# A gated cross-attention block: the softmax denominators by reciprocal and multiply in quarters, and one desk piece two steps earlier

## The chip, the core and the metric

The kernel runs on one core of a Trainium2 chip. The metric is device time of one execution in microseconds (us). Before: 1598.71 us, the median of three runs (1596.83 to 1600.61). One more execution was recorded by the hardware profiler; every duration below is from that one.

## What is computed

```python
x = x + tanh(g_xattn) * xattn(layernorm(x), ctx, ctx)      # x (1, 2048, 256), ctx (1, 1601, 256)
x = x + tanh(g_ffn)   * ffn(layernorm(x))

def xattn(q, k, v):                      # 16 heads of 64
    Q, K, V = q @ Wq, k @ Wk, v @ Wv
    A = softmax(Q @ K.T / sqrt(64))      # 2048 x 1601 a head
    return concat(A @ V) @ Wo

def ffn(x):                              # 256 -> 768 -> 256, activations rounded to 16 bits,
    x = act_qdq(x)                       # weights to 4 bits in blocks of 32
    up, gate = act_qdq(x @ Wup), act_qdq(x @ Wgate)
    gate = act_qdq(gate * qdq_u16(sigmoid(gate)))
    return act_qdq(gate * up) @ Wdown
```

## The kernel before

All operands are float32. The attention works on 8 pairs of heads. A pair (a *window* in the code) has 4 chunks of 512 queries, and a chunk has 13 steps, one for each tile of 128 keys (the last has 65). Step t of a chunk does the following on the five engines, all in one fixed order written out by hand; each engine runs its own list, and semaphores tie them together.

- TensorE (PE): the score products of the step for both heads (128 keys x 2 x 512 queries, into one of two PSUM buffers `sc`); then some *units* (below); then, at some steps, one *desk piece*; more units; then the value products of the step before, summed in the PSUM bank `ob`. The first unit of a step stands between the score products of the two heads, the second behind them, the desk piece behind the second, and the other units behind the piece (`AHEAD`).
- ScalarE (ACT): the exponential of the scores into a ring of 4 SBUF buffers, then the copies of the desk piece.
- VectorE (DVE) and GpSimd (POOL): the sum of the exponentials over the key tiles, `psum_p`, of 1024 columns; DVE adds the first 256 columns (L737, L741), POOL the other 768 (L453, L457). An exponential waits until the add that read its ring buffer four steps ago is done.
- DVE also takes the maxima. A *unit* is a product of 128 queries with some 400 keys into one of two halves of the PSUM tensor `mb`, and a maximum over it on DVE (L719). 32 units give the softmax shift of a chunk; they are done one chunk ahead. `UNITS_AT` says how many stand in each step: 2, 4, 4, 0, 1, 3, 2, 2, 4, 3, 2, 2, 3. A unit on PE waits until DVE has taken the maximum of the unit two before it.

The *desk* is one PSUM bank that small jobs share in a fixed order, one after the other (`desk_full`, `desk_free`). In a chunk: at step 1 D, the product of `psum_p` with ones, which gives the denominators of the chunk before, the same 64 rows for each head; at steps 4, 8 and 12 a piece of the next pair's K, Q or V (`PREP_AT`; in chunks 0 to 3 these are K0 K1 K2, K3 Q0 Q1, Q2 Q3 V0, V1 V2 V3; K3 and V3 are short); at steps 5 and 9 the output products Oa and Ob of the chunk before; at step 11 T, the turn of the shifts. A K or Q piece is copied by ACT into `stage` and from there in four instructions into its high halves; POOL makes the low halves in two (`split_low`, L473), behind its add of that step; ACT fills `stage` again when POOL is done. Pair 0 has its own order (`FIRST`), in which Q2 and Q3 of pair 0 stand at the first two places, and the last pair has one in which there are no K, Q and V pieces but eight pieces W0 to W7 (`TURNED_AT`, counted in steps of the pair): FFN weights that PE turns, ACT copies and DVE subtracts (L758). In the last pair DVE also quantises the FFN weights at steps in `WEIGHTS_AT` and starts the second layer norm at steps in `LAYERNORM_AT`.

The denominators before the change: DVE turns the desk in blocks of 32 (L765), which gives each partition 16 different values, takes their reciprocal (L768), turns them back into the desk, repeated over 32 columns (L770), all at step 2; at step 3 it multiplies the desk into the chunk's output `o_sb` (L776), which ACT had copied from `ob`, and frees the desk. `o_sb` goes into Oa and Ob. At the very end the last chunk's D, Oa and Ob run with nothing else beside them.

Of the kernel before, what the change touches and what calls it, by code (L numbers as in the profile page):

```python
# [49 lines left out]
N_DN = 3  # L50
W_STEPS = 12
WEIGHTS_AT = [i for i in range(1, STEPS) if i % TT not in (2, 9)][:2 * W_STEPS]
TURNED_AT = [39, 43, 45, 46, 47, 49, 50, 51]
LAYERNORM_AT = [36, 37, 40, 44, 48, 50]
ACT_ROUNDS = [0, 1, 3, 4]
POOL_TILES = [1, 3]
# [10 lines left out]
BEFORE_M = ["K0", "K1", "K2", "K3", "Q0"]  # L67
WITHIN_M = {5: "Q1", 11: "V0", 17: "V1", 23: "V2", 29: "V3"}
PROLOGUE = BEFORE_M + [WITHIN_M[n] for n in sorted(WITHIN_M)] + ["T0"]
D_AT, OA_AT, OB_AT, T_AT, PREP_AT = 1, 5, 9, 11, (4, 8, 12)  # L70
FULL = {}
for _c in range(CHUNKS):
    _d = "3'" if _c == 0 else str(_c - 1)
# [14 lines left out]

AHEAD = (2, 6, 2)
EARLY = sum(UNITS_AT[-LEAD:])  # L90
NORMALISE_AT = {2: 0, 3: 1}
BLOCKS = CHUNK // 32

def desk_order(first=False, last=False):
# [45 lines left out]
def gated_block(nc, x, ctx, g_xattn, g_ffn, wq, wk, wv, wo, w_gate, w_up, w_down, out):  # L141
    whole = ExitStack()
    with whole:
        def sem(name):
            return whole.enter_context(nc.semaphore(name))
# [34 lines left out]
        def sb(name, shape, dt=F32):  # L180
            return att.enter_context(nc.sbuf_tensor(name, shape, dt))
# [14 lines left out]
        ctxT = sb("ctxT", [P, KT, TE])  # L196
        psum_p = sb("psum_p", [P, 2 * CHUNK])
        o_sb = sb("o_sb", [P, 2, CHUNK])
        den_turned = sb("den_turned", [P, BLOCKS, 32])
        den_inv = sb("den_inv", [P, BLOCKS])  # L200
        stage = sb("stage", [P, CHUNK])
        w_qkv = [sb(f"w_{n}", [P, KT, P]) for n in "qkv"]
        w_o = sb("w_o", [P, M])
# [65 lines left out]
        hi_ready, lo_ready, zeroed = sem("hi_ready"), sem("lo_ready"), sem("zeroed")  # L269
        max_full, max_free, nm_ready = sem("max_full"), sem("max_free"), sem("nm_ready")  # L270
        sc_full, exp_done, pv_done = sem("sc_full"), sem("exp_done"), sem("pv_done")
        add_a, add_b, den_step = sem("add_a"), sem("add_b"), sem("den_step")
        o_copied = sem("o_copied")
        wf_in, w_step = [sem(f"wf_in{n}") for n in range(3)], sem("w_step")
        ln_stats = sem("ln_stats")
        lane_max = sem("lane_max")
# [239 lines left out]
        def _(act):  # L516
# [7 lines left out]
            def desk_piece(p, name, b):  # L524
# [40 lines left out]
                if k == "T":  # L565
                    act.wait_ge(desk_full, desk_before(p, name) + 1)
                    if not (isinstance(p, int) and p == -1):
                        act.wait_ge(shift_in, p * (32 * CHUNKS) + 32 * (n or CHUNKS))
                    nc.scalar.activation(nmT[:, :], bank[0:2 * TOK // CHUNKS, 0:P], ACT.Copy).then_inc(desk_free, 1)

            act.wait_ge(consts, 1)
# [46 lines left out]
            with act.Fori(0, PAIRS // 2 - 1) as n:  # L619
                window(1 + 2 * n, 1)  # L620
                window(2 + 2 * n, 0)
            window(PAIRS - 1, 1, last=True)

            act.wait_ge(stats, 2 * TOK)
# [52 lines left out]
        def _(dve):  # L678
# [78 lines left out]
                    dve.wait_ge(w_split, n + 1)  # L757
                    nc.vector.tensor_tensor(lo, desk[:, 0:w], hi.bitcast(F32), ALU.subtract).then_inc(desk_free, 1)  # L758

            def normalise(done, half, p, name):  # L760

                o = o_sb[:, int(name[1]) % 2, :]
                if half == 0:
                    dve.wait_ge(desk_full, desk_before(p, name) + 1)
                    nc.vector.transpose(den_turned[:, :, :].rearrange("p b i -> p (b i)"), desk[:, :])\  # L765
                      .then_inc(den_step, 1)
                    dve.wait_ge(den_step, done * 3 + 1)
                    nc.vector.reciprocal(den_inv[:, :], den_turned[:, :, 0]).then_inc(den_step, 1)  # L768
                    dve.wait_ge(den_step, done * 3 + 2)
                    nc.vector.transpose(desk[:, :].rearrange("p (b i) -> p b i", i=32),  # L770
                                        den_inv[:, :].unsqueeze(2).broadcast_to([P, BLOCKS, 32]))\
                      .then_inc(den_step, 1)
                else:
                    dve.wait_ge(den_step, done * 3 + 3)
                    dve.wait_ge(o_copied, done + 1)
                    nc.vector.tensor_tensor(o, desk[:, :], o, ALU.mult).then_inc(desk_free, 1)  # L776

            def quantise_weights(step):

# [38 lines left out]
            def window(p, b, first=False, last=False):  # L818
                for i in range(STEPS):
                    c, t = i // TT, i % TT  # L820
                    units, chunk = units_at(i, last)
                    for n in units[:AHEAD[2]]:
                        unit_max(p * CHUNKS + chunk, n, False)
                    if i:
                        add(p, i - 1)
                    if t in NORMALISE_AT and not (first and c == 0):
                        normalise(p * CHUNKS + (c - 1), NORMALISE_AT[t], p, "D3'" if c == 0 else f"D{c - 1}")
                    for n in units[AHEAD[2]:]:
                        unit_max(p * CHUNKS + chunk, n, False)
                    name = desk_order(first, last).get(i)  # L830
                    if name:
                        desk_piece(p, name, 1 - b)
                    if last and i in WEIGHTS_AT:
                        quantise_weights(WEIGHTS_AT.index(i))
                    if last and i in LAYERNORM_AT:
                        half = LAYERNORM_AT.index(i)
                        second_layernorm(range(2 * half, 2 * half + 2), p, f"Ob{half // 2}")
                add(p, STEPS - 1)
# [4 lines left out]
                window(1 + 2 * n, 1)  # L843
                window(2 + 2 * n, 0)
            window(PAIRS - 1, 1, last=True)
            for half in range(2):
                normalise(PAIRS * CHUNKS - 1, half, PAIRS, "D3'")
            for name in OUT3:
                desk_piece(PAIRS, name, 0)
                if name[0] == "O":  # L850
# [124 lines left out]
        def _(pe):  # L975
# [22 lines left out]
            def desk_piece(p, name, b):  # L998
# [17 lines left out]
                if k == "O":  # L1016
                    n = int(name[2])
                    prev = name.endswith("'")
                    if not prev:
                        pe.wait_ge(wo_in, p * 16 + 16)  # L1020
                if k == "T":
# [218 lines left out]
```

## Time and profile before

| | |
|---|---|
| median of three runs | 1598.71 us |
| the profiled execution's own time | 1600.61 us |
| its span, first to last instruction | 1598.8 us |
| PE busy | 1484.6 us, 93% |
| DVE busy | 1116.1 us, 70% |
| ACT busy | 735.2 us, 46% |
| POOL busy | 910.8 us, 57% |
| chain that ended last | PE 87%, DVE 7%, ACT 2% |

The busy shares are averages over the whole execution: a load stage to about 54 us, attention to about 1400 us, then the FFN. What a change in the attention loop is worth has to be read from the steps of that loop. Ends of matmuls are modelled, so a PE that is shown busy may still have waited a little; the starts are sharper. An instruction that is held inside its engine shows as a longer one.

### The profile page before, as it was taken

The numbers are of one execution on the slowest core, as the hardware profiler recorded it, in microseconds if no ns is written. First come the engines' busy times: TensorE is split into PE (matmuls) and PEld (weight loads), VectorE is DVE, ScalarE is ACT, GpSimd is POOL, SyncE is SP. The second block draws the span as 40 slices with busy tenths as digits, with TensorE's granted clock in tenths as the row PEclk, the third lists the DMA queues.
The fourth block names the chain that finished last, engine by engine and source line by source line (L and its number), as shares of the span: only waits on it lengthen the run. The fifth ranks groups of instructions, "written<-read, shape, count | busy, mean of one in ns | idle before, by whom it ended". The sixth has DMA issues, their size and how long they took to land.

```text
span 1598.8 us, 21196 instructions
## 1 busy us (share of the span) xinstructions
PE 1484.6 (93%) x6064; PEld 818.7 (51%) x6064; DVE 1116.1 (70%) x1911; ACT 735.2 (46%) x937; POOL 910.8 (57%) x546
## 2 busy tenths in 40 slices
PE   6999999999999999999999999999999999879329
PEld 4544555455455555455545454554555444457217
DVE  6676667666767666767676576667676888867982
ACT  5455435543554345534554355435543333436640
POOL 4576656665766556656665466657665555511240
PEclk8999999999999999999999999999999999979659
DMA  4000000000000000000000000000000100000001
GB/s 107 11 1 1 1 11 4 1 1 11 4 1 1 5 12 1 1 1 11 4 2 1 12 5 1 1 11 4 1 1 1 43 1 1 0 20 1 0 0 53
DMA packets 24459, 14.02 MB, mean 9 GB/s; under 512 B 13962, under 2 KB 24076, under 8 KB 24332
## 3 DMA queue, kind: packets, MB, share of 16 engines
q1 hardware_dynamic: 24332, 12.53, 2.9%
q8 instruction: 56, 0.92, 0.2%
q14 instruction: 71, 0.58, 0.1%
HBM read 10.29 MB, written 2.10 MB: 8 GB/s over the span
## 4 chain that ended last, share of the span: by engine, by line
PE 87%; DVE 7%; ACT 2%; POOL 1%; issue 1%; DMA 1%; SPq 0%; ACTq 0%; POOLq 0%; DVEq 0%
PE scores L977 33%; PE ob L977 26%; PE desk L977 14%; PE mb L977 13%; DVE mx L719 3%; DVE lanes L857 2%; DVE gate L931 1%; ACT k_hh L548 1%; PE scores L994 0%; DVE up L907 0%; POOL gate L510 0%; POOL gate L512 0%; ACT ints L670 0%; DMA v_pair<-in_ctx 0%; DVE psum_p L741 0%
## 5 line engine op out<-in xcount | busy, mean ns | idle before, releaser
L719 DVE TENSOR_REDUCE mx<-mb 128x1 f32<-128x400 f32 x1000 | 560.2, 572 | 394.2 <-PE mb L977 364.9
L457 POOL TENSOR_TENSOR psum_p<-psum_p,ring 128x768 f32<-128x768 f32 (+1 forms) x352 | 644.6, 1831 | 276.5 <-ACT ring L595 252.0
L595 ACT ACTIVATE ring<-scores 128x1024 f32<-128x1024 f32 (+1 forms) x416 | 424.9, 1022 | 628.4 <-PE scores L977 621.5
L977 PE MATMUL ob<-ring,v_pair 128*64 128x512 f32 (+1 forms) x1664 | 447.8, 618 | 1.0 <-ACT ring L595 1.0
L977 PE MATMUL mb<-k_hh,q_hl 128*128 128x400 f32 x1000 | 375.9, 387 | 12.6 <-DVE mx L719 9.8
L977 PE MATMUL scores<-q_hl,k_hh 128*128 128x512 f32 (+1 forms) x832 | 371.1, 446 | 8.6 <-issue 5.5
L977 PEld LDWEIGHTS scores<-q_hl,k_hh 128*128 128x128 f32 (+1 forms) x832 | 154.6, 186 | 359.2 <-issue 187.9
L977 PE MATMUL scores<-q_hm,k_l 65*128 65x512 f32 (+1 forms) x832 | 330.4, 397 | 0.0
L741 DVE TENSOR_TENSOR psum_p<-psum_p,ring 128x256 f32<-128x256 f32 (+1 forms) x352 | 254.3, 723 | 0.4 <-ACT ring L595 0.3
L977 PEld LDWEIGHTS mb<-k_hh,q_hl 128*128 128x128 f32 x1000 | 187.2, 190 | 113.1 <-DVE mx L719 61.0
L977 PEld LDWEIGHTS scores<-q_hm,k_l 65*128 65x128 f32 (+1 forms) x832 | 155.4, 187 | 3.5
L977 PEld LDWEIGHTS ob<-ring,v_pair 128*64 128x64 f32 (+1 forms) x1664 | 83.1, 135 | 129.8 <-issue 100.8
L473 POOL TENSOR_TENSOR q_hl<-stage,q_hm 64x512 fp32r<-64x512 f32 x62 | 83.6, 1348 | 73.7 <-ACT q_hl L548 71.3
L453 POOL TENSOR_TENSOR psum_p<-ring 128x768 f32<-128x768 f32 x32 | 58.1, 1817 | 104.4 <-PE desk L977 68.3
L473 POOL TENSOR_TENSOR k_l<-stage,k_hh 64x512 fp32r<-64x512 f32 (+1 forms) x60 | 67.2, 1120 | 57.3 <-ACT k_hh L548 53.8
L977 PE MATMUL desk<-w_o,o_sb 128*128 128x256 f32 x256 | 67.7, 387 | 3.4 <-DVE o_sb L776 2.6
L548 ACT ACTIVATE k_hh<-stage 64x512 fp32r<-64x512 f32 (+1 forms) x120 | 65.1, 543 | 2.0
L977 PE MATMUL scores<-xq_hi,w_hl 128*128 128x512 f32 x192 | 60.5, 396 | 1.5 <-DVE xq_lo L914 1.5
L977 PE MATMUL desk<-xnT,w_q 128*128 128x512 f32 x124 | 60.1, 608 | 1.4 <-ACT xnT L519 1.4
L544 ACT ACTIVATE stage<-desk 128x512 f32<-128x512 f32 (+1 forms) x61 | 33.8, 554 | 51.7 <-PE desk L977 49.8
L977 PEld LDWEIGHTS desk<-w_o,o_sb 128*128 128x128 f32 x256 | 48.6, 193 | 11.4 <-DVE o_sb L776 3.5
L977 PE MATMUL mb<-ident,part 128*1 128x128 f32 x10 | 2.6, 376 | 54.2 <-DVE part L885 50.3
(154 smaller groups left out, 1128.1 us busy)
## 6 DMA issues: line engine op xcount, KB each, us to landing
xacc<-in_x SPq DMA_DIRECT2D x4, 512.0 KB, 6.6
out<-xacc SPq DMA_DIRECT2D x4, 512.0 KB, 3.1
v_pair<-in_ctx SPq DMA_DIRECT2D x2, 768.0 KB
w_k<-in_L_xattn_Wk SPq DMA_DIRECT2D x16, 64.0 KB, 2.0
w_q<-in_L_xattn_Wq SPq DMA_DIRECT2D x16, 64.0 KB, 2.1
w_v<-in_L_xattn_Wv SPq DMA_DIRECT2D x16, 64.0 KB, 2.1
w_o<-in_L_xattn_Wo SPq DMA_DIRECT2D x8, 128.0 KB, 2.1
q_hm<-nmT SPq DMA_DIRECT2D x64, 2.0 KB
```

Source lines behind the costliest of these rows:

```text
L453: nc.gpsimd.tensor_tensor(acc, ring[:, (i - 1) % RING, SPLIT:], ring[:, i % RING, SPLIT:], ALU.add).then_inc(add_b, 2)
L457: nc.gpsimd.tensor_tensor(acc, acc, ring[0:rows, i % RING, SPLIT:], ALU.add)\
L473: nc.gpsimd.tensor_tensor(lo[b][h][own, cols], staged[own, 0:w], hi[b][h][own, cols].bitcast(F32), ALU.subtract).then_inc(lo_ready, 1)
L544: nc.scalar.activation(staged[:, 0:w], bank[:, 0:w], ACT.Copy).then_inc(desk_free, 1)
L548: last = nc.scalar.activation(dst[to][h][half * D:(half + 1) * D, cols], staged[h * D:(h + 1) * D, 0:w], ACT.Copy)
L595: nc.scalar.activation(ring[0:rows, i % RING, :], sc[i % 2][0:rows, :], ACT.Exp, scale=SCALE)\
L719: nc.vector.tensor_reduce(mx[:, h, j, u:u + 1], bank[:, 0:MPIECES[u][1]], AX.X, ALU.max)\
L741: nc.vector.tensor_tensor(acc, acc, ring[0:rows, i % RING, 0:SPLIT], ALU.add)\
L857: nc.vector.tensor_reduce(lanes[:, n, it:it + 1], src, AX.X, ALU.max, apply_absolute_value=True).then_inc(lane_max, 1)
L931: nc.vector.scalar_tensor_tensor(out=gate[:, it, :], in0=int_s[it % 2], scalar=SIG - 1, in1=int_a[it % 2], op0=ALU.min, op1=ALU.mult).then ...
L977: return nc.tensor.matmul(out_, lhsT, rhs, start=start, stop=stop)
```

## The change

The denominators are no longer turned. ACT copies the desk, all 128 x 512 of it, into a new SBUF tensor `rden` and frees the desk. DVE works in place on quarters of 128 columns: reciprocal of `rden`, then `o_sb` times `rden` into `o_sb`, at steps 2, 3, 4 and 7. `o_ready` counts the quarters; PE waits for two of them before Oa and for four before Ob, and ACT waits for all four before it fills `rden` again. The first K, Q or V piece of a chunk stands at step 2 instead of 4, and in pair 0's first chunk the second Q piece too. In the last pair the weight pieces W0 to W7 stand at other steps.

```diff
--- before.py
+++ after.py
@@ -50,7 +50,7 @@
 N_DN = 3
 W_STEPS = 12
 WEIGHTS_AT = [i for i in range(1, STEPS) if i % TT not in (2, 9)][:2 * W_STEPS]
-TURNED_AT = [39, 43, 45, 46, 47, 49, 50, 51]
+TURNED_AT = [41, 42, 43, 45, 46, 47, 49, 50]
 LAYERNORM_AT = [36, 37, 40, 44, 48, 50]
 ACT_ROUNDS = [0, 1, 3, 4]
 POOL_TILES = [1, 3]
@@ -67,7 +67,7 @@
 BEFORE_M = ["K0", "K1", "K2", "K3", "Q0"]
 WITHIN_M = {5: "Q1", 11: "V0", 17: "V1", 23: "V2", 29: "V3"}
 PROLOGUE = BEFORE_M + [WITHIN_M[n] for n in sorted(WITHIN_M)] + ["T0"]
-D_AT, OA_AT, OB_AT, T_AT, PREP_AT = 1, 5, 9, 11, (4, 8, 12)
+D_AT, OA_AT, OB_AT, T_AT, PREP_AT = 1, 5, 9, 11, (2, 8, 12)
 FULL = {}
 for _c in range(CHUNKS):
     _d = "3'" if _c == 0 else str(_c - 1)
@@ -88,8 +88,7 @@
 
 AHEAD = (2, 6, 2)
 EARLY = sum(UNITS_AT[-LEAD:])
-NORMALISE_AT = {2: 0, 3: 1}
-BLOCKS = CHUNK // 32
+QUARTERS = {2: 0, 3: 1, 4: 2, 7: 3}
 
 
 def desk_order(first=False, last=False):
@@ -196,8 +195,7 @@
         ctxT = sb("ctxT", [P, KT, TE])
         psum_p = sb("psum_p", [P, 2 * CHUNK])
         o_sb = sb("o_sb", [P, 2, CHUNK])
-        den_turned = sb("den_turned", [P, BLOCKS, 32])
-        den_inv = sb("den_inv", [P, BLOCKS])
+        rden = sb("rden", [P, CHUNK])
         stage = sb("stage", [P, CHUNK])
         w_qkv = [sb(f"w_{n}", [P, KT, P]) for n in "qkv"]
         w_o = sb("w_o", [P, M])
@@ -269,8 +267,8 @@
         hi_ready, lo_ready, zeroed = sem("hi_ready"), sem("lo_ready"), sem("zeroed")
         max_full, max_free, nm_ready = sem("max_full"), sem("max_free"), sem("nm_ready")
         sc_full, exp_done, pv_done = sem("sc_full"), sem("exp_done"), sem("pv_done")
-        add_a, add_b, den_step = sem("add_a"), sem("add_b"), sem("den_step")
-        o_copied = sem("o_copied")
+        add_a, add_b, den_inv = sem("add_a"), sem("add_b"), sem("den_inv")
+        o_copied, o_ready = sem("o_copied"), sem("o_ready")
         wf_in, w_step = [sem(f"wf_in{n}") for n in range(3)], sem("w_step")
         ln_stats = sem("ln_stats")
         lane_max = sem("lane_max")
@@ -567,6 +565,13 @@
                     if not (isinstance(p, int) and p == -1):
                         act.wait_ge(shift_in, p * (32 * CHUNKS) + 32 * (n or CHUNKS))
                     nc.scalar.activation(nmT[:, :], bank[0:2 * TOK // CHUNKS, 0:P], ACT.Copy).then_inc(desk_free, 1)
+                if k == "D":
+                    c = int(name[1])
+                    done = (p - 1 if name.endswith("'") else p) * CHUNKS + c
+                    if not (isinstance(p, int) and p == 0 and c == 0):
+                        act.wait_ge(o_ready, done * 4)
+                    act.wait_ge(desk_full, desk_before(p, name) + 1)
+                    nc.scalar.activation(rden[:, :], desk[:, :], ACT.Copy).then_inc(desk_free, 1)
 
 
             act.wait_ge(consts, 1)
@@ -620,6 +625,7 @@
                 window(1 + 2 * n, 1)
                 window(2 + 2 * n, 0)
             window(PAIRS - 1, 1, last=True)
+            desk_piece(PAIRS, "D3'", 0)
 
 
             act.wait_ge(stats, 2 * TOK)
@@ -757,23 +763,17 @@
                     dve.wait_ge(w_split, n + 1)
                     nc.vector.tensor_tensor(lo, desk[:, 0:w], hi.bitcast(F32), ALU.subtract).then_inc(desk_free, 1)
 
-            def normalise(done, half, p, name):
-
-                o = o_sb[:, int(name[1]) % 2, :]
-                if half == 0:
-                    dve.wait_ge(desk_full, desk_before(p, name) + 1)
-                    nc.vector.transpose(den_turned[:, :, :].rearrange("p b i -> p (b i)"), desk[:, :])\
-                      .then_inc(den_step, 1)
-                    dve.wait_ge(den_step, done * 3 + 1)
-                    nc.vector.reciprocal(den_inv[:, :], den_turned[:, :, 0]).then_inc(den_step, 1)
-                    dve.wait_ge(den_step, done * 3 + 2)
-                    nc.vector.transpose(desk[:, :].rearrange("p (b i) -> p b i", i=32),
-                                        den_inv[:, :].unsqueeze(2).broadcast_to([P, BLOCKS, 32]))\
-                      .then_inc(den_step, 1)
-                else:
-                    dve.wait_ge(den_step, done * 3 + 3)
+            def normalise(done, q, p, name):
+
+                cols = slice(q * P, (q + 1) * P)
+                half = name[1]
+                if q == 0:
+                    dve.wait_ge(desk_free, desk_before(p, name) + 1)
                     dve.wait_ge(o_copied, done + 1)
-                    nc.vector.tensor_tensor(o, desk[:, :], o, ALU.mult).then_inc(desk_free, 1)
+                nc.vector.reciprocal(rden[:, cols], rden[:, cols]).then_inc(den_inv, 1)
+                dve.wait_ge(den_inv, done * 4 + (q + 1))
+                o = o_sb[:, int(half) % 2, cols]
+                nc.vector.tensor_tensor(o, o, rden[:, cols], ALU.mult).then_inc(o_ready, 1)
 
             def quantise_weights(step):
 
@@ -823,8 +823,8 @@
                         unit_max(p * CHUNKS + chunk, n, False)
                     if i:
                         add(p, i - 1)
-                    if t in NORMALISE_AT and not (first and c == 0):
-                        normalise(p * CHUNKS + (c - 1), NORMALISE_AT[t], p, "D3'" if c == 0 else f"D{c - 1}")
+                    if t in QUARTERS and not (first and c == 0):
+                        normalise(p * CHUNKS + (c - 1), QUARTERS[t], p, "D3'" if c == 0 else f"D{c - 1}")
                     for n in units[AHEAD[2]:]:
                         unit_max(p * CHUNKS + chunk, n, False)
                     name = desk_order(first, last).get(i)
@@ -843,8 +843,8 @@
                 window(1 + 2 * n, 1)
                 window(2 + 2 * n, 0)
             window(PAIRS - 1, 1, last=True)
-            for half in range(2):
-                normalise(PAIRS * CHUNKS - 1, half, PAIRS, "D3'")
+            for q in range(4):
+                normalise(PAIRS * CHUNKS - 1, q, PAIRS, "D3'")
             for name in OUT3:
                 desk_piece(PAIRS, name, 0)
                 if name[0] == "O":
@@ -1016,6 +1016,8 @@
                 if k == "O":
                     n = int(name[2])
                     prev = name.endswith("'")
+
+                    pe.wait_ge(o_ready, (p - 1 if prev else p) * (4 * CHUNKS) + (4 * n + 2 + 2 * "ab".index(name[1])))
                     if not prev:
                         pe.wait_ge(wo_in, p * 16 + 16)
                 if k == "T":
```

## Rows read from the trace of the kernel before

**Rows 1.** Busy time by stretch: us, PE, PEld, DVE, ACT, POOL, granted clock, DMA

```profile
290.00:1200.00 910.00, 899.90 (x3656) 473.46 (x3654) 621.46 (x1096) 435.38 (x564) 580.33 (x346) 0.99 0.02 4
...
1240.30:1281.80 41.50, 39.87 (x151) 19.11 (x149) 35.77 (x64) 13.98 (x15) 22.31 (x12) 0.96 0.12 39
...
1359.40:1392.70 33.30, 31.42 (x135) 14.91 (x133) 29.47 (x51) 17.50 (x23) 21.89 (x12) 1.00 0.00 0
```

**Rows 2.** Timeline of PE, pair 3, chunk 1: start, duration, instruction [idle before]

```profile
611.67 0.50 PE L977 MATMUL scores<-q_hl,k_hh 128*128 128x512 f32 x1
...
613.91 0.45 PE L977 MATMUL mb<-k_hh,q_hl 128*128 128x402 f32 x1 [0.20 <-DVE mx L719]
...
615.29 0.50 PE L977 MATMUL scores<-q_hl,k_hh 128*128 128x512 f32 x1
...
617.43 0.50 PE L977 MATMUL scores<-q_hl,k_hh 128*128 128x512 f32 x1
...
618.00 0.35 PE L977 MATMUL mb<-k_hh,q_hl 128*128 128x402 f32 x1
618.18 0.39 PE L977 MATMUL scores<-q_hl,k_hh 128*128 128x512 f32 x1
...
620.14 0.50 PE L977 MATMUL scores<-q_hl,k_hh 128*128 128x512 f32 x1
...
622.21 0.54 PE L977 MATMUL mb<-k_hh,q_hl 128*128 128x402 f32 x1
```

**Rows 3.** Timeline of DVE, the same chunk

```profile
614.10 0.71 DVE L765 STREAM_TRANSPOSE den_turned<-desk 128x512 f32<-128x512 f32 x1
614.84 0.25 DVE L768 RECIPROCAL den_inv<-den_turned 128x16 f32<-128x16 f32 x1
615.13 0.73 DVE L770 STREAM_TRANSPOSE desk<-den_inv 128x512 f32<-128x512 f32 x1
615.77 1.02 DVE L719 TENSOR_REDUCE mx<-mb 128x1 f32<-128x400 f32 x2
...
617.03 0.68 DVE L776 TENSOR_TENSOR o_sb<-desk,o_sb 128x512 f32<-128x512 f32 x1
...
618.88 0.86 DVE L741 TENSOR_TENSOR psum_p<-psum_p,ring 128x256 f32<-128x256 f32 x1
```

**Rows 4.** Timeline of POOL, the same chunk

```profile
614.19 1.82 POOL L457 TENSOR_TENSOR psum_p<-psum_p,ring 128x768 f32<-128x768 f32 x1 [1.99 <-ACT ring L595]
617.63 1.83 POOL L457 TENSOR_TENSOR psum_p<-psum_p,ring 128x768 f32<-128x768 f32 x1 [1.62 <-ACT ring L595]
619.94 1.83 POOL L457 TENSOR_TENSOR psum_p<-psum_p,ring 128x768 f32<-128x768 f32 x1 [0.48 <-ACT ring L595]
```

**Rows 5.** Timeline of SyncE's queue at the end of pair 2

```profile
557.45 0.96 SPq L363 DMA_DIRECT2D w_k<-in_L_xattn_Wk  x2
```

**Rows 6.** Three lines by source: duration ns min/median/max, first and last start

```profile
L768 DVE RECIPROCAL den_inv<-den_turned x32: 253/253/255, 108.5 to 1394.6; 128x16 f32<-128x16 f32 x32
...
L794 DVE RECIPROCAL winv<-wsc x6: 244/292/296, 1257.6 to 1435.7; 128x24 f32<-128x24 f32 x6
...
L875 DVE RECIPROCAL inv<-sc x4: 150/150/154, 1406.6 to 1546.0; 1x1 f32<-1x1 f32 x3, 1x2 f32<-1x2 f32 x1
```

**Rows 7.** Timeline of ACT, pair 3, chunk 1

```profile
608.20 0.59 ACT L606 ACTIVATE o_sb<-ob 128x512 f32<-128x512 f32 x1
...
621.56 1.02 ACT L595 ACTIVATE ring<-scores 128x1024 f32<-128x1024 f32 x1 [0.48 <-PE scores L977]
```

**Rows 8.** The chain that ended last, from the last D on: start, us, what

```profile
1392.70 1.10 PE desk L977 x4
...
1396.38 2.09 PE desk L977 x4
...
1398.49 0.76 DVE xacc L750
```

## The prediction

> **What bounds the kernel now.** I read the busy time by stretch first. In the middle of the attention loop TensorE (PE) is busy 899.90 of 910 us, VectorE (DVE) 621.46, ScalarE (ACT) 435.38, GpSimd (POOL) 580.33 [rows 1]. So a saving has to be a saving of PE's time, and any wait of PE is a loss. In the last pair of heads DVE also quantises the FFN weights and is nearly full: 35.77 of 41.5 us in its first chunk, 29.47 of 33.3 in its last [rows 1].
>
> Next I read PE's timeline of one chunk (pair 3, chunk 1) step by step; a step starts at its first score product. Step 2 runs from 611.67 to 615.29, 3.62 us; step 3 from there to 617.43, 2.14 us, and it has no unit of maxima. One unit holds PE for 0.18 us (618.00 to the next product at 618.18) [rows 2]. Step 2 has four units, so it would last 2.14 + 4 x 0.18 = 2.86 us if PE never waited: it loses 0.76 us. The row at 613.91 names the releaser, DVE's maxima: the two mb banks are full, and four units in a row come faster than DVE empties them. The busy share hides most of this wait. Step 4, with one unit and the K3 piece, lasts 2.71 us to 620.14; without the piece 2.14 + 0.18 = 2.32.
>
> Then DVE, POOL and ACT of the same chunk. DVE's normalisation is 0.71 + 0.25 + 0.73 us at step 2 and 0.68 us at step 3, 2.37 us in all [rows 3]. The reader should compare DVE's add at 618.88, 0.86 us long, with POOL's add from 617.63 to 619.46 [rows 3, 4]: the DVE add of 256 columns ends 0.28 us after POOL's instruction does. Both of its operands are in SBUF. The 16-column reciprocal at 614.84 lies inside POOL's add of 614.19 and still takes 0.25 us, and the old multiply at 617.03 has one operand in PSUM. So an instruction with two SBUF operands is held while POOL runs, one with a single SBUF operand is not.
>
> **The change, part by part.**
>
> *The piece moved from step 4 to step 2.* PE issues it between units two and three, while DVE catches up. A full piece (512 columns a product) is longer than the 0.76 us wait and hides all of it; K3 (66 columns, chunk 1) costs 0.39 us (2.71 - 2.32) and hides only that. Gain per pair 3 x 0.76 + 0.39 = 2.67 us; over pairs 0 to 6, 18.7 us. In the first chunk of pair 0 two full Q pieces now come in neighbouring steps; ACT must wait there for POOL's low halves before it reuses the stage, so I take that chunk's gain as zero. K0 is now needed two steps sooner: SP asks for its weights at 557.45 [rows 5], and the moved K0 starts about 570, one chunk (41.5 us, from the 31 distances between the first and the last of the 32 reciprocals [rows 6]) before 611.67. The 12 us between cover the load; a late load would put its lateness on PE once in a pair. POOL's split of the piece and ACT's copies move up with it.
>
> *The denominators' copy on ACT.* One 128x512 copy from PSUM, as the one of 0.59 us at 608.20 [rows 7], in each of 32 chunks. ACT is idle for half of the loop [rows 1]: nothing. Without that cover it is 32 x 0.59 = 19 us.
>
> *Four quarters on DVE.* Each is a reciprocal of 128 columns and a multiply of 128. The reciprocals shown are 0.150 us for one element, 0.253 for 16, 0.292 for 24 [rows 6]. The slope from 16 to 24 gives 0.253 + 112 x 0.0049 = 0.80 us; growth in proportion to 24 gives 1.56 us; the slope over all three (0.0062) gives 0.94, which I take, being between the two and fitting all three sizes. The multiply without a hold is an add of half the columns, about 0.29 us. 
>
> Now the holds. The new multiply has both operands in SBUF, the old one had not. The trace has no such multiply: below, no hold (0.29 us); above, until POOL's instruction ends. I take the second, as the nearest rows, DVE's adds, do. Chunk 1 by hand: the first reciprocal starts where the transpose did, 614.10, to 615.04; its multiply is held by POOL's add (614.19 to 616.01), and DVE goes on at 616.09. Two maxima and an add: 617.36. Second reciprocal to 618.30, held by POOL's add to 619.46: 619.53. Maximum of step 4: 620.02. The add then comes 0.08 us behind POOL's start at 619.94, is held to 621.77: 621.97. Third reciprocal to 622.91. ACT's exponential of step 5 started 1.42 us after the step (621.56 and 620.14) and lasts 1.02 [rows 2, 7]; the step now starts 0.39 us earlier, so POOL's next add runs from 622.27 to 624.09 and holds the multiply. DVE takes step 5's first maximum at 624.16 to 624.73. PE needs it for its third unit, which stood 2.07 us into step 5 (622.21) and could now run at 621.82. PE waits 2.97 us; behind the waiting unit stand the value products of step 4 and all of step 6. Net of the gain, chunk 1 loses 2.58.
>
> In the other chunks the longer piece gives DVE 1 to 2 us more, but POOL's split of a K or Q piece lies across the second quarter. Bounds 0 and 2.97; I take 0.6, one short hold, near the lower end for the longer piece. Net -0.16 each. A pair loses 2.58 - 3 x 0.16 = 2.1; six pairs 12.6; pair 0, 2.58 - 2 x 0.16 = 2.3. The fourth quarter, at step 7, has a long step 8 with a piece behind it: nothing.
>
> The Trainium skill (SBUF — State Buffer, Who interferes with whom) says that a VectorE instruction with two SBUF inputs contends with a GpSimd one that reads SBUF, and whichever is first keeps the shared pair to its end. The add at 618.88 agrees. By that rule the sum below stands; with the multiplies free it would be about 17 us of gain.
>
> *Last pair.* No piece moves to step 2 there. A chunk gets 2.55 us of DVE work and four holds of about half a POOL add (0.91 each): 6.2 us. DVE idles 41.5 - 35.77 = 5.7 us, of which the six steps with quarters have 6/13, 2.6. Loss 3.6 in each of three chunks. In the last chunk there are no units, but the weight pieces moved to steps 2 and 3 wait for DVE on the desk; 3 us. Together 13.8, bounds 0 and 4 x 6.2 = 25.
>
> *The end.* Before: from the last D at 1392.70 to DVE's first residual add at 1398.49, 5.79 us [rows 8]. After: D 1.10, copy and handover 0.7, four quarters with POOL idle at 1.26 each, 5.05; Oa's 2.09 us run beside the last two quarters. 6.85, so +1.0.
>
> **Sum.** 12.6 + 2.3 + 13.8 + 1.0 = 29.7 us on the profiled execution's 1600.6, 1630.3. The median of the runs is 1.9 us lower, so 1628.
>
> **Rivals.** *Holds do not reach PE (faster).* DVE has about 1.5 us of slack between the first quarter and step 5; if the holds of a chunk stay under it, the gain stands. -18.7, last pair +1 to +5, end +1: about 1585. For it: four units with a piece between them leave DVE long pauses, PE's order is otherwise the same. Against it: four instructions of the chain meet POOL. 16%.
> *They cancel.* Losses only in chunk 1 and the last pair, both smaller. Within 3 us of before, 8%.
> *A longer reciprocal.* Between 0.94 and the proportional 1.56 us, from 1.2 on: DVE then has 1 to 2.5 us more in each chunk, and about half of it reaches PE in 32 chunks: 16 to 40 us more, 1644 to 1668. For it: no size over 24 columns is shown. Against: the slope over the three sizes. 15%. The Trainium skill's repeat count (the page on perf modes, above) points to this case.
> *The moved piece hides nothing,* because ACT or POOL falls behind it: 18.7 us more, 1647. 8%.
>
> **How the numbers follow.** The forecast itself has 53%, with 1612 to 1650 as its own range (other chunks' stalls 0 to 1.05, last pair 5 to 25). 0.2% is 3.2 us, about what measurement of this kernel can tell from no change. Faster 16%, same 8%, slower 76%. The range 1600 to 1652 leaves out the faster rival and the long end of the third.
>
> **What would show it.** Step 2 plus step 4 shorter by 0.76 us in chunks with a full piece, 0.39 in chunk 1. New multiplies longer than 0.3 us that end just behind a POOL instruction. A PE wait on DVE's maxima in step 5, near 3 us in chunk 1. Reciprocals of 0.94 us. DVE nearly without pause in the last pair. The prediction is wrong if the multiplies are not held, or the order of holds shifts by a tenth of a us at the ties.

## The result, and the profile after

The kernel after takes 1652.24 us (median of four runs, 1646.7 to 1656.48) against 1598.24 for the kernel before beside it; ratio 1.035, 95% interval 1.0322 to 1.0378. Slower, as forecast, but by 54 us where 29.7 were forecast, and 0.24 us above the top of the forecast's range. The profiled spans are 1652.8 and 1598.8 us, also 54.0 apart, so the traces can be compared stretch by stretch.

First the busy time by stretch, which answers to [rows 1] (the same columns): the middle of the loop, the last pair's first chunk, and its last chunk.

```profile
300.00:1220.00 920.00, 894.33 (x3611) 466.51 (x3610) 752.18 (x1171) 443.75 (x581) 573.30 (x344) 0.99 0.02 4
1266.93:1314.78 47.85, 41.45 (x151) 20.07 (x150) 43.24 (x68) 14.76 (x17) 22.08 (x12) 0.93 0.10 34
1407.80:1444.29 36.49, 32.26 (x136) 14.88 (x135) 30.03 (x54) 17.18 (x23) 22.48 (x12) 1.00 0.00 1
```

In the loop PE now misses 25.7 us of 920 where it missed 10.1 of 910; DVE went from 68% to 82%. The last pair's first chunk grew from 41.5 to 47.85 us, and DVE's work in it by 7.5 us, more than the chunk. The page's groups name the wait (busy us, mean ns of one, idle before, releaser):

```profile
L977 PE MATMUL mb<-k_hh,q_hl 128*128 128x400 f32 x1000 | 378.9, 394 | 44.9 <-DVE mx L725 42.5
...
L747 DVE TENSOR_TENSOR psum_p<-psum_p,ring 128x256 f32<-128x256 f32 (+1 forms) x352 | 294.7, 837 | 0.9 <-ACT ring L600 0.7
...
L776 DVE TENSOR_TENSOR o_sb<-o_sb,rden 128x128 f32<-128x128 f32 x128 | 137.2, 1072 | 4.4
...
L773 DVE RECIPROCAL rden<-rden 128x128 f32<-128x128 f32 x128 | 120.6, 942 | 2.0 <-ACT rden L574 2.0
```

The units of maxima on PE wait 42.5 us for DVE, against 9.8 before. A reciprocal takes 0.942 us, as forecast; a multiply 1.072 on average, between 0.291 and 1.682. DVE's adds are longer too, 0.837 on average against 0.723 before.

The time per pair, from its first score product to the next pair's, after minus before:

| | forecast | measured, us |
|---|---|---|
| up to pair 0 | 0 | -0.3 |
| pair 0 | 2.3 | 3.2 |
| pairs 1 to 6 | 12.6 | 23.7 (4.4, 5.2, 4.3, 2.6, 1.5, 5.8) |
| last pair, to the last D | 13.8 | 25.0 (chunks 6.4, 7.9, 7.5, 3.2) |
| from the last D on | 1.0 | 2.4 |
| sum | 29.7 | 54.0 |

**The moved piece.** The first score products of steps 2, 3, 4 and 5 on PE, pair 3, chunk 0 (a chunk with a full K piece), and of steps 4 and 5 in chunk 1:

```profile
581.63 0.50 PE L977 MATMUL scores<-q_hl,k_hh 128*128 128x512 f32 x1
...
586.22 0.50 PE L977 MATMUL scores<-q_hl,k_hh 128*128 128x512 f32 x1
...
588.36 0.50 PE L977 MATMUL scores<-q_hl,k_hh 128*128 128x512 f32 x1
...
590.68 0.50 PE L977 MATMUL scores<-q_hl,k_hh 128*128 128x512 f32 x1
...
630.07 0.50 PE L977 MATMUL scores<-q_hl,k_hh 128*128 128x512 f32 x1
...
632.39 0.50 PE L977 MATMUL scores<-q_hl,k_hh 128*128 128x512 f32 x1
```

Steps 2 and 4 last 4.59 and 2.32 us, 6.90 together; before they were 3.62 and 4.04 in this chunk, 7.66. The 0.76 us came. In chunk 1 step 4 is 2.32 against 2.71 [rows 2]: 0.39.

**The holds.** DVE, POOL and PE in steps 4 to 6 of pair 3, chunk 1; this answers to [rows 2 to 4]:

```profile
630.02 0.94 DVE L773 RECIPROCAL rden<-rden 128x128 f32<-128x128 f32 x1
631.00 1.25 DVE L776 TENSOR_TENSOR o_sb<-o_sb,rden 128x128 f32<-128x128 f32 x1
632.17 0.56 DVE L725 TENSOR_REDUCE mx<-mb 128x1 f32<-128x402 f32 x1
632.65 2.05 DVE L747 TENSOR_TENSOR psum_p<-psum_p,ring 128x256 f32<-128x256 f32 x1
634.63 0.94 DVE L773 RECIPROCAL rden<-rden 128x128 f32<-128x128 f32 x1
635.60 1.25 DVE L776 TENSOR_TENSOR o_sb<-o_sb,rden 128x128 f32<-128x128 f32 x1
636.78 1.04 DVE L725 TENSOR_REDUCE mx<-mb 128x1 f32<-128x400 f32 x2
...
630.27 1.83 POOL L455 TENSOR_TENSOR psum_p<-psum_p,ring 128x768 f32<-128x768 f32 x1 [0.73 <-ACT ring L600]
632.59 1.83 POOL L455 TENSOR_TENSOR psum_p<-psum_p,ring 128x768 f32<-128x768 f32 x1 [0.49 <-ACT ring L600]
634.91 1.80 POOL L455 TENSOR_TENSOR psum_p<-psum_p,ring 128x768 f32<-128x768 f32 x1 [0.49 <-ACT ring L600]
...
637.39 0.70 PE L977 MATMUL mb<-k_hh,q_hl 128*128 128x402 f32 x1 [2.58 <-DVE mx L725]
638.03 1.98 PE L977 MATMUL ob<-ring,v_pair 128*64 128x512 f32 x4
639.93 0.80 PE L977 MATMUL scores<-q_hl,k_hh 128*128 128x512 f32 x1
```

Add up the ends. POOL's three adds end at 632.10, 634.42 and 636.71; DVE's multiply, add and multiply end at 632.25, 634.70 and 636.85: each just behind. Of the kernel's 128 multiplies 115 start inside a POOL instruction, and every one of these ends 0.15 to 0.16 us behind it. Step 5 starts at 632.39; DVE takes its first maximum 4.39 us later and PE its third unit 5.00 us later. The forecast had 4.41 and 4.98. What it did not have stands in the last two rows: the value products then take 1.98 us instead of 1.08, and the next score product 0.80 instead of 0.50. The granted clock of steps 5 to 7 of chunk 1 in pairs 1 to 6 (behind the length and the busy times of the five engines, each with its count, the sixth figure is the clock):

```profile
283.72:296.70 12.98, 10.40 (x38) 5.35 (x36) 9.84 (x16) 3.19 (x4) 5.48 (x3) 0.87 0.00 0
455.39:469.64 14.25, 11.67 (x37) 5.74 (x36) 9.91 (x16) 3.19 (x4) 5.45 (x3) 0.76 0.00 1
632.39:645.31 12.92, 10.34 (x37) 5.20 (x36) 9.90 (x16) 3.19 (x4) 5.46 (x3) 0.87 0.00 0
804.00:815.38 11.38, 8.79 (x38) 4.67 (x36) 9.84 (x16) 3.19 (x4) 5.48 (x3) 1.00 0.00 1
978.05:989.43 11.38, 8.80 (x37) 4.67 (x36) 9.84 (x16) 3.19 (x4) 5.46 (x3) 1.00 0.00 0
1148.16:1162.47 14.31, 11.73 (x38) 5.74 (x36) 9.90 (x16) 3.19 (x4) 5.46 (x3) 0.76 0.00 1
```

In pairs 4 and 5 the clock stayed at its upper level (2.4 GHz) and the stretch took 11.38 us; in the others it fell to the lower (1.2 GHz) for part of the stretch, behind the same wait, and the stretch took 1.5 to 2.9 us more.

**The last pair.** DVE, POOL and PE in step 8 of its first chunk, and the granted clock of step 8 and of the stretch from step 12 of the second chunk into the third:

```profile
1288.74 1.93 DVE L747 TENSOR_TENSOR psum_p<-psum_p,ring 128x256 f32<-128x256 f32 x1
1290.60 0.94 DVE L773 RECIPROCAL rden<-rden 128x128 f32<-128x128 f32 x1
1291.57 1.26 DVE L776 TENSOR_TENSOR o_sb<-o_sb,rden 128x128 f32<-128x128 f32 x1
...
1292.97 0.98 DVE L725 TENSOR_REDUCE mx<-mb 128x1 f32<-128x402 f32 x2
...
1288.57 1.83 POOL L455 TENSOR_TENSOR psum_p<-psum_p,ring 128x768 f32<-128x768 f32 x1 [0.67 <-ACT ring L600]
1290.89 1.80 POOL L455 TENSOR_TENSOR psum_p<-psum_p,ring 128x768 f32<-128x768 f32 x1 [0.49 <-ACT ring L600]
...
1293.53 1.18 PE L977 MATMUL mb<-k_hh,q_hl 128*128 128x400 f32 x2 [3.60 <-DVE mx L725]
...
1288.37:1296.55 8.18, 4.58 (x15) 1.92 (x13) 7.79 (x12) 1.14 (x2) 3.63 (x2) 0.77 0.00 0
...
1354.20:1371.96 17.76, 16.02 (x40) 6.74 (x38) 10.93 (x20) 4.26 (x5) 5.57 (x3) 0.62 0.01 1
```

Step 8 starts at 1288.37. Its third unit waits 3.60 us for a maximum that stands behind a held add (its end 0.28 us behind POOL's), a reciprocal, a held multiply (0.15 us behind) and a short reciprocal of the FFN weights. There is no K, Q or V piece in the last pair's step 8 to cover any of it: before, the step lasted 3.63 us here, 4.58 in a pair with pieces. It now lasts 8.18.

**The end.** The chain from the last D on, which answers to [rows 8]:

```profile
1444.29 1.10 PE desk L977 x4
...
1446.11 0.96 DVE rden L773
...
1447.10 0.29 DVE o_sb L776
...
1450.95 0.67 DVE xacc L756
```

D to the first residual add is 6.66 us, forecast 6.85, 5.79 before: +0.87. With POOL idle a multiply takes 0.29. The other 1.5 us of the 2.4 lie behind that add. e1, e2 and e11 below end in the same way, and there the whole end is 0.0 to 0.6 us longer than before, so the 1.5 us do not come with the change in every execution.

### The profile page after: what moved, and what is told of

Read it like the earlier page. It is cut to its first block, busy times and chain, and to the rows that moved or that the text cites. A ratio compares the mean times of both kernels' runs of the same rounds, so it can differ in the third digit from the quotient of the medians.

```text
span 1652.8 us, 21502 instructions
## 1 busy us (share of the span) xinstructions
PE 1503.9 (91%) x6064; PEld 823.2 (50%) x6064; DVE 1312.4 (79%) x2039; ACT 754.5 (46%) x969; POOL 909.1 (55%) x546
## 4 chain that ended last, share of the span: by engine, by line
PE 69%; DVE 19%; issue 7%; ACT 3%; POOL 1%; DVEq 1%; DMA 0%; SPq 0%; ACTq 0%; POOLq 0%
PE scores L977 26%; PE ob L977 20%; PE mb L977 12%; PE desk L977 11%; DVE mx L725 5%; DVE rden L773 4%; DVE psum_p L747 4%; DVE lanes L857 1%; DVE gate L931 1%; DVE psum_p L743 1%; DVE o_sb L776 1%; DVE up L907 0%; PE scores L994 0%; ACT k_hh L546 0%; POOL gate L508 0%
## 5 line engine op out<-in xcount | busy, mean ns | idle before, releaser
L725 DVE TENSOR_REDUCE mx<-mb 128x1 f32<-128x400 f32 x1000 | 553.1, 568 | 246.9 <-PE mb L977 228.4
L977 PE MATMUL ob<-ring,v_pair 128*64 128x512 f32 (+1 forms) x1664 | 456.1, 628 | 1.0 <-ACT ring L600 0.9
L977 PE MATMUL mb<-k_hh,q_hl 128*128 128x400 f32 x1000 | 378.9, 394 | 44.9 <-DVE mx L725 42.5
L977 PE MATMUL scores<-q_hl,k_hh 128*128 128x512 f32 (+1 forms) x832 | 375.0, 451 | 8.0 <-issue 4.9
L977 PE MATMUL scores<-q_hm,k_l 65*128 65x512 f32 (+1 forms) x832 | 333.8, 401 | 0.0
L747 DVE TENSOR_TENSOR psum_p<-psum_p,ring 128x256 f32<-128x256 f32 (+1 forms) x352 | 294.7, 837 | 0.9 <-ACT ring L600 0.7
L776 DVE TENSOR_TENSOR o_sb<-o_sb,rden 128x128 f32<-128x128 f32 x128 | 137.2, 1072 | 4.4
L773 DVE RECIPROCAL rden<-rden 128x128 f32<-128x128 f32 x128 | 120.6, 942 | 2.0 <-ACT rden L574 2.0
```

Of the source, the lines that this page charges most:

```text
L725: nc.vector.tensor_reduce(mx[:, h, j, u:u + 1], bank[:, 0:MPIECES[u][1]], AX.X, ALU.max)\
L747: nc.vector.tensor_tensor(acc, acc, ring[0:rows, i % RING, 0:SPLIT], ALU.add)\
L773: nc.vector.reciprocal(rden[:, cols], rden[:, cols]).then_inc(den_inv, 1)
L776: nc.vector.tensor_tensor(o, o, rden[:, cols], ALU.mult).then_inc(o_ready, 1)
L977: return nc.tensor.matmul(out_, lhsT, rhs, start=start, stop=stop)
```

## The experiments

All ten ran three rounds (e10 five) beside the kernel before, whose medians were 1599.6 to 1599.8. Pairs 0 to 6 and the last pair are differences to the kernel before, from the traces. The profiled executions of e5 and e6 took 1606.41 and 1607.6 us, about 6 less than the medians, so their two columns add up to less than the medians say. e3, e5, e6 and e7 leave part of the normalisation out; only their times count.

| run | median us | ratio, 95% interval | pairs 0-6 | last pair |
|---|---|---|---|---|
| kernel after | 1652.24 | 1.0322 to 1.0378 | +26.9 | +25.0 |
| e1 piece back at 4 | 1688.89 | 1.0501 to 1.0595 | +69.8 | +19.8 |
| e2 third quarter at 6 | 1686.58 | 1.0527 to 1.0563 | +63.0 | +22.7 |
| e3 one operand | 1646.71 | 1.0261 to 1.0321 | +25.9 | +19.0 |
| e5 short reciprocals | 1612.37 | 1.0042 to 1.0102 | -1.3 | +7.5 |
| e6 no hold | 1613.51 | 1.0070 to 1.0111 | -2.9 | +8.2 |
| e7 no hold, short | 1580.32 | 0.9848 to 0.9888 | -19.3 | +0.2 |
| e8 before, one unit moved | 1586.73 | 0.9898 to 0.9938 | -14.7 | -1.3 |
| e9 last pair turned | 1630.61 | 1.0162 to 1.0204 | +28.2 | +4.6 |
| e10 before, two units moved | 1578.68 | 0.9836 to 0.9883 | -23.8 | -0.1 |
| e11 unit from step 5 to 3 | 1671.09 | 1.0412 to 1.0490 | +45.1 | +20.4 |

**e1, the piece back at step 4.**

```diff
-D_AT, OA_AT, OB_AT, T_AT, PREP_AT = 1, 5, 9, 11, (2, 8, 12)
+D_AT, OA_AT, OB_AT, T_AT, PREP_AT = 1, 5, 9, 11, (4, 8, 12)
```

> The kernel after with only the first K, Q or V piece put back from step 4 (PREP_AT 4, 8, 12); the quarters stay at 2, 3, 4 and 7. Theory A (the multiplies of two SBUF operands are held by GpSimd, VectorE comes late to the maxima of step 5, and the short step 4 leaves it no time): step 2 goes back to about 3.6 us and the 2.67 us a pair are lost again, but step 4 is 1.7 us longer and the waits of step 5 (0.82, 0.55, and 2.84 with up to 1.8 more in step 6 in chunk 1) mostly go. Pairs 0 to 6 then lie between 0 and 12 us over the kernel before, the last pair stays at +25: 1624 to 1640. Theory B (it was moving the piece that cost the time, the quarters are harmless): pairs 0 to 6 as before, and only the last pair is longer: about 1625. Theory C (the length of VectorE's work counts, wherever it stands): no change from 1652.

All three missed: 1688.89. Moving the piece had been helping. Step 2 went back to 3.62 us, the step 5 waits of chunks 0, 2 and 3 shrank to 0.07 to 0.15, but chunk 1 kept 3.1 to 4.2 in step 5, and in chunk 3 step 8 lost 2.2 to 2.8. The adds, not the multiplies, are held longer there: mean 0.973 us against 0.847 in the kernel after (the 320 adds of 128 partitions); two in a row of chunk 3 took 1.61 and 2.04. Moving one piece shifts every later start against POOL's adds, and with it who comes first; that this shift is the whole of the 37 us was not tested by itself.

**e2 and e11, the same work elsewhere.**

```diff
-QUARTERS = {2: 0, 3: 1, 4: 2, 7: 3}
+QUARTERS = {2: 0, 3: 1, 6: 2, 7: 3}
```

> The kernel after with the third quarter at step 6 instead of 4. Theory A (held multiply late in step 4, before the three maxima of step 5): the waits of step 5 vanish, in chunk 1 the clock's drop behind them too; steps 2 and 4 keep their 0.76 us. Pairs 0 to 6 come out at 0 to 18 us under the kernel before, the last pair stays about 25 over: 1605 to 1627. Theory C (four reciprocals and multiplies are too much work for VectorE anywhere): the wait only goes to steps 7 and 8, and the time stays within 8 us of 1652.

1686.58, worse than the rival had it, and in its way: step 5's wait fell (chunks 0, 2, 3: to nothing; chunk 1: 0.7), and step 8 lost 2.2 us or more in every chunk of pairs 0 to 6 that has quarters. DVE and PE in steps 7 and 8 of pair 3, chunk 0 of e2:

```profile
613.62 1.42 DVE L747 TENSOR_TENSOR psum_p<-psum_p,ring 128x256 f32<-128x256 f32 x1
614.97 0.94 DVE L773 RECIPROCAL rden<-rden 128x128 f32<-128x128 f32 x1
615.94 1.43 DVE L776 TENSOR_TENSOR o_sb<-o_sb,rden 128x128 f32<-128x128 f32 x1
617.29 1.04 DVE L725 TENSOR_REDUCE mx<-mb 128x1 f32<-128x402 f32 x2
...
617.91 0.93 PE L977 MATMUL mb<-k_hh,q_hl 128*128 128x400 f32 x2 [1.73 <-DVE mx L725]
```

The third quarter in step 6 makes everything behind it late, and step 8 has four units. e11 takes the other side, a unit out of step 5 instead of the quarter:

```diff
-UNITS_AT = [2, 4, 4, 0, 1, 3, 2, 2, 4, 3, 2, 2, 3]
+UNITS_AT = [2, 4, 4, 1, 1, 2, 2, 2, 4, 3, 2, 2, 3]
```

> The kernel after with one of step 5's three units moved to step 3, which has none (UNITS_AT 2, 4, 4, 1, 1, 2, ...). If the waits of step 5 are there because its third unit needs a maximum that stands behind the held third quarter: step 5 loses only what is left for its second unit, chunk 1 some 2 us less and no half clock behind it, pairs 0 to 6 go from +27 to between -10 and +10: 1625 to 1640 in all. If VectorE simply lacks the time between steps 2 and 5, the wait turns up at step 3 or 4 and the time stays within 6 us of 1652.

1671.09, so both theories missed. Step 5 of chunk 1 got 3.0 to 4.2 us shorter, all of its wait; step 3 of chunk 1 got 0.9 us of wait, step 6 of chunks 1 and 3 got 1.2, and step 8 of both got 2.2 to 3.3 longer. Cause and place are two things: DVE lacks the time between steps 2 and 8, and in e1, e2 and e11 the wait was paid where a later group of units stands.

**e3, a multiply of one operand.**

```diff
-nc.vector.tensor_tensor(o, o, rden[:, cols], ALU.mult)
+nc.vector.tensor_scalar(o, o, ROUND, ROUND, ALU.add, ALU.subtract)
```

> The kernel after with each multiply replaced by one that reads a single SBUF operand (o_sb plus ROUND minus ROUND, 128 columns, in place): the division by the denominators is left out, everything else stands. Theory A (the holds): these take some 0.2 to 0.3 us whatever GpSimd does, against 1.07 mean; VectorE has 3 us more in each chunk, the waits of steps 5 and 6 go, and the gain of step 2 stands. -18.7 in pairs 0 to 6, +5 in the last pair, +1 at the end: 1578 to 1595. Theory C (the reciprocals' 0.94 us stand ahead of the maxima, holds or not): over 1630.

1646.71, and it does not speak against the holds, since it did not remove them. The line by source (minimum, median, maximum ns):

```profile
L776 DVE TENSOR_SCALAR o_sb<-o_sb x128: 226/1028/1626, 108.0 to 1443.9; 128x128 f32<-128x128 f32 x128
```

An instruction that takes 0.226 us alone, with one operand in SBUF, has a median of 1.028; 108 of the 128 start inside a POOL instruction and end 0.08 to 0.09 us behind it. It is held as the multiply is. The Trainium skill (SBUF — State Buffer, Who interferes with whom) says that tensor_scalar can run in a mode that uses both port pairs and then contends with GpSimd; the trace agrees, by these 108.

**e5, e6 and e7, a square.** Reciprocals long (128 columns) or short (16), multiplies held or replaced by something of their free length that is never held.

```diff
-nc.vector.reciprocal(rden[:, cols], rden[:, cols])            # e5, e7
+nc.vector.reciprocal(rden[:, few], rden[:, few])              # few: 16 of the 128 columns
-nc.vector.tensor_tensor(o, o, rden[:, cols], ALU.mult)        # e6, e7
+nc.vector.reciprocal(o24, o24)                                # o24: 24 columns of o_sb
```

> The kernel after with each reciprocal cut to 16 of its 128 columns (0.25 us instead of 0.94); the other columns are multiplied by the denominator itself, so most of the reciprocals are left out. Theory A (the holds): the multiplies start 0.69 us sooner but mostly inside the same GpSimd instruction and end where they ended, mean above 1.3 us; so VectorE gains little where it counts: 1630 to 1648. Theory C (length of work): VectorE has 2.8 us less a chunk, more than the 2.55 that were added, and the time falls to 1580 to 1595, as with one-operand multiplies.

> The kernel after with each multiply replaced by a reciprocal of 24 columns of o_sb in place, which takes the 0.29 us that a free multiply of 128 takes and, like the other reciprocals, is not held by GpSimd: the division by the denominators is left out, the reciprocals of 128 columns stay. A run before this one, with a one-operand instruction in the multiply's place, did not take the hold away (0.96 us mean, 0.23 at the least). Theory A (the holds of the multiplies are what VectorE lacks in steps 4 to 8): 0.78 us less a quarter, the waits of steps 5, 6 and 8 go, the 0.76 us of step 2 stay: 1581 to 1600. Theory C2 (the reciprocals' 0.94 us are what counts, because they stand ahead of the maxima and cannot be shared): over 1625.

> As the kernel with reciprocals of 24 columns in the multiplies' place, and the reciprocals of rden cut to 16 of 128 columns too: most of the normalisation is left out. VectorE then has 2.1 us a chunk for it, 0.3 less than in the kernel before. If VectorE's time is the whole of the loss, the moved piece is worth what the steps show, 18.7 us in pairs 0 to 6, and the last pair and the end cost nothing: 1575 to 1583. If the piece, the copy on ScalarE or the other places of the weights (rival) cost anything, it stays over 1590. With the other three it makes a square: long or short reciprocals, held multiplies or none; if the two terms add, long without hold = 1652 - 1612 + this one.

The replaced lines by source, e5 first, then e6:

```profile
L777 DVE TENSOR_TENSOR o_sb<-o_sb,rden x128: 291/1733/1962, 106.7 to 1402.2; 128x128 f32<-128x128 f32 x128
```

```profile
L776 DVE RECIPROCAL o_sb<-o_sb x128: 302/303/304, 109.7 to 1405.5; 128x24 f32<-128x24 f32 x128
```

| against the kernel before, us | multiplies held | not held |
|---|---|---|
| reciprocals of 128 columns | +54.0 | +13.9 (e6) |
| of 16 columns | +12.6 (e5) | -19.3 (e7) |

Neither theory wins alone. The hold is worth 40 us with long reciprocals and 32 with short ones; the reciprocals' length is worth 41 and 33. In e5 81 of the 128 multiplies end behind a POOL instruction, as theory A had it (median 1.733; the mean of 1.241 is below A's 1.3), and still most of the time came back: a multiply got 0.17 us longer by starting sooner, and the reciprocal gave 0.70. Both are DVE time ahead of the maxima, and taking either away shortens PE's waits by about as much. DVE spends on a chunk's four quarters 4 x (0.942 + 1.072) = 8.1 us in the kernel after, 5.9 in e5, 5.0 in e6, 2.2 in e7, and 2.37 went before [rows 3].

e7 also settles the rest of the change. With DVE's share back at what it was, -19.3 us is left in pairs 0 to 6 (forecast for the moved piece -18.7): the copy on ScalarE costs nothing that shows there. The +0.2 in the last pair is a net figure. Step 8 of its first chunk still takes 5.32 us against 3.62, behind a held add and the fourth quarter, and what makes up for it is mostly a lower clock in the profile of before (step 12 of that chunk 5.56 us against 4.53). No weight piece stands in that chunk; the places where they do stand cost nothing that shows.

**e9, the last pair as before.** Transposes, reciprocal of 16 columns and multiply at steps 2 and 3 in the last pair alone, weights at their old places.

```diff
+if isinstance(p, int) and p >= PAIRS - 1:      # in normalise: the old three steps, rden used for the turned block
+    ...
-TURNED_AT = [41, 42, 43, 45, 46, 47, 49, 50]
+TURNED_AT = [39, 43, 45, 46, 47, 49, 50, 51]
```

> The kernel after with the denominators of the last pair turned as before (in blocks of 32, on VectorE, the desk held until step 3; weight pieces at their old places), and quarters in pairs 0 to 6 only. If the last pair's +25 and the end's +2.4 come from the quarters there: both go, and pairs 0 to 6 stay at their +27: 1622 to 1630. If the last pair only inherits a lateness from the pairs before it: over 1640.

1630.61, 0.6 us above the first theory's range. The last pair falls from +25.0 to +4.6, so 20 us of it go with the quarters (and with the weights' places, which e7 shows at nothing). The +4.6 stand in the second and third chunk, where the clock falls behind a wait of 1.75 us (step 12 +1.14, steps 0 and 1 +1.93 and +2.70); the kernel after shows +1.12, +1.93 and +2.72 at the same place (clock 0.62 in the last row of the last pair above). The kernel before has the same wait there, PE busy 3.19 of 4.94 us, and keeps clock 1.00 behind it; so do e1 and e11.

**e8 and e10, the gain without the quarters.** The kernel before, with units of step 2 moved to step 4:

```diff
-UNITS_AT = [2, 4, 4, 0, 1, 3, 2, 2, 4, 3, 2, 2, 3]
+UNITS_AT = [2, 4, 3, 0, 2, 3, 2, 2, 4, 3, 2, 2, 3]      # e8
+UNITS_AT = [2, 4, 2, 0, 3, 3, 2, 2, 4, 3, 2, 2, 3]      # e10
```

> The kernel before with one of step 2's four units of maxima moved to step 4 (UNITS_AT 2, 4, 3, 0, 2, ...), nothing else. If the 0.76 us that TensorE loses in step 2 are the fourth unit's wait for VectorE, and step 4 with its piece has room for it: step 2 shorter by 0.94 (the wait and the unit's 0.18), step 4 longer by 0.18: 0.76 in each of 27 or 28 chunks, 1577 to 1581. If VectorE is late for the units behind step 2 anyway: the wait goes to step 4 or 5 and the time stays at 1595 to 1602.

> The kernel before with two of step 2's four units moved to step 4 (UNITS_AT 2, 4, 2, 0, 3, ...). One unit moved took 0.65 us off step 2 and put 0.18 on step 4; step 2 then still lasts 2.97 us against 2.68 without a wait, so 0.29 are left. Theory (step 2 loses to VectorE's lateness, and the piece in step 4 gives it the time): step 2 goes to 2.50, step 4 to 3.07: another 0.29 a chunk, 1577 to 1580. Rival (step 4's three maxima come too late behind its add): the wait goes to step 4 or 5 and the time is 1586 or more.

1586.73 and 1578.68: e10 beats both kernels, ratio 0.986. e8 fell between its two forecasts: step 2 gave 0.65, not 0.94, because DVE is late for its third unit too. e10 takes the rest, as its theory had it. Its first score products of steps 2 to 5, pair 3, chunk 0:

```profile
561.23 0.50 PE L977 MATMUL scores<-q_hl,k_hh 128*128 128x512 f32 x1
...
563.73 0.50 PE L977 MATMUL scores<-q_hl,k_hh 128*128 128x512 f32 x1
...
565.87 0.50 PE L977 MATMUL scores<-q_hl,k_hh 128*128 128x512 f32 x1
...
570.26 0.50 PE L977 MATMUL scores<-q_hl,k_hh 128*128 128x512 f32 x1
```

Step 2 is 2.50 and step 4 4.39, 6.90 together, as in the kernel after, against 7.66 before. In chunk 1, where the moved piece is short and gave 0.39, e10 gains 0.70. The 0.76 us were there for the order of the units alone. The last pair, which has its own table of units, does not move.

## Why the prediction was wrong

- *The moved piece* was right: 0.76 and 0.39 us a chunk in the trace, -19.3 in e7, forecast 18.7 (which counts the first chunk of pair 0, though the text sets its gain at zero; without it 17.9). *The copy on ACT* at nothing was right (e7). *The reciprocal* was right: 0.942 for 0.94. For the longer price, the Trainium skill's repeat count of 8 (VectorE: DVE Perf Modes, Walkthrough: the 8-slice pipeline in each mode), from which 1.19 us was estimated, the measurement decides against the estimate.
- *The holds* were right in kind, and chunk 1's in size: where the clock stayed up (pairs 4 and 5) the chunk lost 2.56 and 2.58 us, forecast 2.58. That it fits to 0.02 us is luck: the wait of 2.97 is 2.91 by the forecast's own times (624.73 - 621.82), step 5 grew by 2.84, and 0.11 to 0.14 more in step 9 was not forecast. **The missed term is the clock behind that wait.** In pairs 1, 2, 3 and 6 the same chunk lost 4.1 to 5.5. Over pairs 1 to 6 chunk 1 cost 24.4 us for 15.5, so 8.9 are PE at its lower level. The trace of before has the same thing, and the sum did not use it: pair 5 starts behind 2.56 us in which PE stood still, and its steps 0 and 1 take 8.28 us at a granted clock of 0.61, against 5.38 at 1.00 in pair 4:

```profile
731.07:736.45 5.38, 5.38 (x24) 2.87 (x23) 3.99 (x7) 2.65 (x3) 1.61 (x2) 1.00 0.27 61
900.96:909.24 8.28, 8.28 (x22) 4.62 (x22) 3.36 (x6) 2.05 (x2) 1.34 (x1) 0.61 0.10 21
```

- *The other chunks* were priced a little low: stalls of 0.95 (chunks 0 and 2, with 0.12 in step 9) and 0.6 (chunk 3) for 0.6. Together they gave -0.7 us for -2.9 over six pairs, and about 2 us of that is luck of the clock where pairs meet (pair 5's first chunk is 1.16 us shorter than before); at equal clock they cost 0.2 a pair.
- **The last pair failed: 25.0 for 13.8.** It was priced by shares (DVE's idle time in the steps with quarters, half a POOL add for each hold), not step by step as chunk 1 was, and it came out at the upper bound of 25. The price of nothing for the fourth quarter rested on the piece in step 8; the last pair has none there, and step 8 lost 4.56 us in its first two chunks. Removing the holds takes 16.8 us of the 25.0 (e6), cutting the reciprocals 17.5 (e5), both all of it (e7). The clock took part: 0.77 in step 8 of the first chunk, 0.62 in 1354.20 to 1371.96, where steps 12, 0 and 1 hold 5.8 us, and e9 shows those 5.8 without the quarters. e1 and e11, whose last pair is the same code, keep clock 1.00 there and lose 19.8 and 20.4 us. So about 20 us are the quarters', where 13.8 were forecast, and about 5 the clock's in this execution.
- *The end* was right to the first residual add (+0.87 for +1.0); the cause of 1.5 us more behind it stays open.
- *"One with a single SBUF operand is not held"* was too wide a reading of one reciprocal. It is right for the reciprocal and wrong for e3's instruction. No term rested on it, but the choice of e3 did.
- The rival of a longer reciprocal gave a time that fits (1644 to 1668) for a reason that did not happen.
- The range "1612 to 1650" comes out as 1607 to 1648 from the bounds beside it (twenty stalls of 0 to 1.05, last pair 5 to 25); no term in it stood for the clock.

What stays open: why the clock falls behind one wait and not behind the same wait in the next pair. The four runs of the kernel after spread over 9.8 us, and the two long ones have the lower mean clock (0.951 and 0.952, against 0.956 and 0.958).

## What to carry to other kernels

A saved wait on the bound engine can often be had by moving what waits; try the order before paying for it with work on the engine that caused the wait. Here the work put on VectorE took 3.4 times what it replaced, once its holds are counted (8.1 us a chunk for 2.37), and none of the places tried in the chunk was free for it. Price a last or special stage by its own rows: what covers a step in the loop may not be there, and what a wait costs can include the clock behind it.

## What the runs showed of the hardware

- A VectorE instruction of two SBUF operands that starts while a GpSimd tensor_tensor runs ends just behind it, however short it is alone: 0.15 us behind for a multiply of 128 columns (0.29 us alone), 0.28 to 0.29 for an add of 256 (0.41 alone). A fp32 tensor_scalar of one SBUF operand is held too (0.226 to 1.626 us), a reciprocal of one is not (0.935 to 0.954 over 128 of them).
- Reciprocal on 128 partitions: 0.253, 0.292 and 0.942 us for 16, 24 and 128 columns, 6.2 ns a column from 16 to 128; a single element on one partition takes 0.150.
- Starts 0.06 us apart decide who holds whom (DVE's add at 632.65 behind POOL's at 632.59: 2.05 us instead of 0.41). Nine adds of the kernel after start at most 0.03 us behind POOL's and are not held (0.41 us); there POOL's add takes 2.1 us instead of 1.83.
- Moving one piece, one quarter or one unit by two steps made the kernel after 19 to 37 us longer with the same work in it (e11, e2, e1).
